# GpSimd's second scan input in a buffer of its own behind product 0, and a projection stage that loads ahead and works by halves

### Which function is being tuned?

```python
xz = x @ in_proj_w.T                       # x: group-normalized
xi, z = split(xz)
xc = silu(depthwise_conv3x3(xi) + conv_b)  # 192 channels
xs = four scan orders of xc
dts, B, C = split(x_proj(xs))
delta = softplus(dt_proj(dts) + dt_b)
h = exp(delta * A) * h + delta * xs * B    # 16 states a channel, along 4096 tokens
y = sum over states of h * C, + Ds * xs
y = layernorm(y summed over the four orders) * ln_w + ln_b
x = x + (y * silu(z)) @ out_proj_w.T       # the projection stage
```

### What was edited?

GpSimd makes the input of a group's eighth state behind product 0 into a buffer of its own, `bup`, and no longer in place behind product 4; that of the seventh stays in place behind product 3. The second delta u moves from behind product 18 to behind product 21, and `brep` for the next window is loaded behind state 21 of the window before, not at state 1 of its own. To make room for `bup` the taps of only one layer are kept: `tapw` is halved, `wx` gets a buffer of its own, and where the layer switches (three times) the weights are loaded again and multiplied anew. The projection stage's first loads are issued 8 ticks before the other engines begin it, and TensorE's steps take one half of the channels a tick, with the later steps of the other engines moved by one or two ticks (ScalarE's from 12, 17, 22 and 26 to 13, 19, 24 and 28, VectorE's from 24 and 37 to 26 and 38, GpSimd's from 27 to 29).

```diff
+        bup = sb("bup", [128, T])
...
-        tapw = sb("tapw", [XROWS, 2 * TAPS * D])
+        tapw = sb("tapw", [XROWS, TAPS * D])
+        wx = sb("wx", [CH, 2, D])
...
+        def post_lead(overlapped):
+            return X_LEAD if overlapped else 0
@@ SyncE, pre @@
+                if switched(j):
+                    sp.wait_ge(cu_p, C8 * UNITS * done.pre)
+                    sp.dma_start(tap, a[("L0_", "L1_")[l] + "conv_w"].partition_broadcast(CH)).then_inc(tap_in, 16)
@@ SyncE, post: after the first loads (the other engines: before their ticks) @@
+                for _ in range(post_lead(overlapped)):
+                    yield
...
-                        if s == 22:
+                        if s == 23:
                             sp.wait_ge(pv_p, m + 1)
@@ SyncE, scan @@
+            load_b(0)
             load_u(1)
...
                     if i == 1:
-                        load_b(w)
                         load_c(NQ - 1, w)
...
+                        if i == 21:
+                            load_b(w + 1)
@@ TensorE, post @@
-                        if overlapped and s in SUM_AT:
-                            i = SUM_AT.index(s)
+                        at = s - s % 2
+                        h = s % 2
+                        if overlapped and at in SUM_AT:
+                            i = SUM_AT.index(at)
...
-                        if s == 15:
+                        if s in (15, 17):
+                            h = (s - 15) // 2
...
-                        if s == 20:
+                        if s in (21, 22):
...
-                        if s == 35:
+                        if s in (35, 36):
@@ VectorE, scan @@
-                    dve.wait_ge(bup_g, 2 * G + i % 2 + 1)
-                    dve.tensor_tensor_scan(hs[:, n % RH, :], slot(n), dur[:, 2 * (G % 2) + i % 2, :], init,
+                    dve.wait_ge(bup_g, 2 * G + 2 - i % 2)
+                    dve.tensor_tensor_scan(hs[:, n % RH, :], slot(n), bup[:, :] if i % 2 else dur[:, 2 * (G % 2), :], init,
@@ GpSimd, scan @@
             def input_on_pool(n):
                 w, G, j = n // NT, n // GT, n % 2
-                pool.wait_ge(bu_v, others(n - 2) + 1)
-                if n % NT == GT - 2:
+                if n % NT == GT - 1:
                     pool.wait_ge(brep_in, 16 * (w + 1))
                 v = dur[:, 2 * (G % 2) + j, :]
-                pool.tensor_tensor(v, v, brep[:, :], ALU.mult).then_inc(bup_g, 1)
+                if j:
+                    pool.wait_ge(du_in[G % 2], 32 * (G // 2 + 1))
+                    after(pool, scan_v, n - GT + 1)
+                    to = bup[:, :]
+                else:
+                    pool.wait_ge(bu_v, others(n - 2) + 1)
+                    to = v
+                pool.tensor_tensor(to, v, brep[:, :], ALU.mult).then_inc(bup_g, 1)
...
-                    if i % GT in (3, 4):
+                    if i % GT == 0:
+                        input_on_pool(w * NT + i + 7)
+                    if i % GT == 3:
                         input_on_pool(w * NT + i + 3)
-                    if w + 1 < W and i in (17, 18):
-                        delta_u(i - 17, w + 1)
+                    if w + 1 < W and i in (17, 21):
+                        delta_u((i - 17) // 4, w + 1)
```

More of the change, by code:

```diff
@@ L282, in build_program @@
         brep = sb("brep", [128, T])
+        bup = sb("bup", [128, T])
         carry = sb("carry", [128, NT])
         sd = sb("sd", [128, 4096])
-        tapw = sb("tapw", [XROWS, 2 * TAPS * D])
-        tap = tapw[0:CH, :].rearrange("p (l t d) -> p l t d", l=2, t=TAPS)
+        tapw = sb("tapw", [XROWS, TAPS * D])
+        tap = tapw[0:CH, :].rearrange("p (t d) -> p t d", t=TAPS)
+        wx = sb("wx", [CH, 2, D])
         dtw = tapw[XD:XROWS, 0:2 * K * D].rearrange("p (l k d) -> p l k d", l=2, k=K)
@@ L344, in build_program @@
         pp = sd[0:CH + 1, 3936:4032]
-        convb = dtr[0:CH, :, :].rearrange("p r t -> p (r t)")[:, 0:2 * TAPS * D].rearrange("p (l t d) -> p l t d", l=2, t=TAPS)
         durf = dur[:, :, :].rearrange("p r t -> p (r t)")
-        wx = durf[0:CH, 0:2 * D].rearrange("p (l d) -> p l d", l=2)
         selb_f = durf[0:CH, 384:896].rearrange("p (q n) -> p q n", q=NQ)
@@ L423, in build_program @@
         x_in = sem("x_in")
+        tap_in, tap_v = sem("tap_in"), sem("tap_v")
         st_v = sem("st_v")
@@ L497, in landed, with switches, switched @@
             return (one, size * (m + 1)) if overlapped else (of_lane[c % LANES], size * (c // LANES + 1))
+        def switches(j):
+            return sum(order[n][1] != order[n - 1][1] for n in range(1, j + 1))
+        def switched(j):
+            return j > 0 and order[j][1] != order[j - 1][1]
         def x_lead(job, overlapped):
@@ L517, in _ @@
                 load(wz[:, l, :], a[p + "in_w"][:, D:2 * D])
-                load(convb[:, l], a[p + "conv_w"].partition_broadcast(CH))
+                if l == 0:
+                    load(tap, a[p + "conv_w"].partition_broadcast(CH))
                 load(cb[:, l, :], a[p + "conv_b"][:, :])
@@ L801, in pre @@
                                 pe.wait_ge(gn_v, 4 * done.pre + 4)
+                                after(pe, tap_v, switches(j))
                             after(pe, ev_a, U - 1)
@@ L804, in pre @@
                         if t < TAPS:
-                            mm = pe.matmul(bank, tap[:, l, t, h * CH:(h + 1) * CH],
+                            mm = pe.matmul(bank, tap[:, t, h * CH:(h + 1) * CH],
                                            xb[:, c * ROWS + t // 3:c * ROWS + t // 3 + ROWS, t % 3:t % 3 + SIDE],
@@ L839, in post @@
-                        if s == 15:
-                            if overlapped:
+                            if h == 0:
+                                pe.wait_ge(arrived, n)
+                                if i == 0:
+                                    after(pe, px_v, through(m, c, overlapped))
+                            v = buf[:, h, :]
+                            if l == 0 and k in (1, 3):
+                                v = v.rearrange("p (w r) -> p r w", r=ROWS)
+                            mm = pe.matmul(ps[0:CH, bank + h, :], eye[:, :] if k < K else dg[:, l, h, :], v,
+                                           start=(i == 0), stop=(i == K))
@@ L841, in post @@
+                            if h == 1:
+                                mm.then_inc(sm_p, 1)
+                        if s in (15, 17):
+                            h = (s - 15) // 2
+                            if h == 0 and overlapped:
                                 pe.wait_ge(ys_a, m + 1)
-                            else:
+                            elif h == 0:
                                 pe.wait_ge(yt_v, c + 1)
                                 after(pe, px_v, through(m, c, overlapped))
-                            for h in range(2):
-                                pe.matmul(ps[0:CH, bank + h, :], cen[:, :], lane(c, overlapped).ys[:, h, :], start=True, stop=False)
-                                mm = pe.matmul(ps[0:CH, bank + h, :], crs[:, :], lane(c, overlapped).ys[:, 1 - h, :], start=False, stop=True)
@@ L848, in post @@
-                            mm.then_inc(ct_p, 1)
-                        if s == 20:
[L850 to L853, removed]
-                        if s == 35:
[L855 to L858, removed]
+                            pe.matmul(ps[0:CH, bank + h, :], cen[:, :], lane(c, overlapped).ys[:, h, :], start=True, stop=False)
@@ new lines, in post @@
+                            mm = pe.matmul(ps[0:CH, bank + h, :], crs[:, :], lane(c, overlapped).ys[:, 1 - h, :], start=False, stop=True)
+                            if h == 1:
+                                mm.then_inc(ct_p, 1)
+                        if s in (21, 22):
+                            h = s - 21
+                            if h == 0:
+                                pe.wait_ge(xc_a, m + 1)
+                            mm = pe.matmul(ps[0:CH, bank, :], o192[:, :], lane(c, overlapped).zq[:, h, :], start=(h == 0), stop=(h == 1))
+                            if h == 1:
+                                mm.then_inc(pv_p, 1)
@@ L859, in post @@
+                        if s in (35, 36):
+                            h = s - 35
+                            if h == 0:
+                                pe.wait_ge(pg_g, m + 1)
+                            mm = pe.matmul(ps[0:CH, bank + 1, :], wo[:, l, h, :], lane(c, overlapped).ys[:, h, :], start=(h == 0), stop=(h == 1))
+                            if h == 1:
+                                mm.then_inc(pj_p, 1)
                     yield
@@ L1110, in post @@
                         v = lane(c, overlapped)
-                        if overlapped and s == 12:
+                        if overlapped and s == 13:
                             act.wait_ge(sm_p, 5 * m + 5)
@@ L1114, in post @@
                             act.activation(v.ys[:, :, :], ps[0:CH, v.bank:v.bank + 2, :], ACT.Identity).then_inc(ys_a, 1)
```

(24 more changed lines are left out.)

### Where does the old version spend its time?

The page is one execution under the profiler, slowest core; times in us unless marked ns, Lnnn a source line. Parts: engine busy times, 40 slices in busy tenths (PEclk is TensorE's granted clock), DMA queues, the critical chain, the costliest instruction groups (busy, mean ns, idle before and its releaser), DMA issues.

```text
span 12058.5 us, 94250 instructions
## 1 busy us (share of the span) xinstructions
PE 8904.7 (74%) x26272; PEld 2246.7 (19%) x26272; DVE 10157.8 (84%) x6020; ACT 7059.9 (59%) x10794; POOL 9743.3 (81%) x4231
## 2 busy tenths in 40 slices
PE   6876677876779667778777777787677976777746
PEld 2211111211112111212112121122111221121112
DVE  3899988899889988889888897898888888888841
ACT  4665555664556555576556765566655665557726
POOL 3799988888888988888888887888888888888830
PEclk8875566865779567778677776787677976777756
DMA  4666688566776566556675668766677656655530
GB/s 98 138 140 127 132 145 147 141 133 135 147 146 147 133 142 162 135 124 153 151 165 131 126 147 147 143 142 137 132 148 150 142 131 153 146 142 125 122 97 6
DMA packets 1781576, 1630.40 MB, mean 135 GB/s; under 512 B 1323950, under 2 KB 1325264, under 8 KB 1781052
## 3 DMA queue, kind: packets, MB, share of 16 engines
q1 hardware_dynamic: 1781052, 1624.37, 62.0%
HBM read 624.25 MB, written 194.51 MB: 68 GB/s over the span
## 4 chain that ended last, share of the span: by engine, by line
issue 24%; POOL 19%; DVE 19%; PE 19%; ACT 8%; SPq 6%; DMA 5%; DVEq 0%; POOLq 0%; ACTq 0%
POOL pr L1593 12%; DVE ps L1501 8%; DVE hs L1516 8%; POOL dur L1601 4%; PE ps L836 3%; PE ps L1001 3%; SPq L702 3%; PE ps L805 3%; POOL us L1584 2%; DVE hs L1512 2%; PE ps L988 2%; ACT dec L1255 2%; DMA sd<-y_d 1%; PE ps L963 1%; PE ps L979 1%
## 5 line engine op out<-in xcount | busy, mean ns | idle before, releaser
L1593 POOL TENSOR_TENSOR pr<-hs,crep 128x1024 f32<-128x1024 f32 x3072 | 7190.3, 2353 | 1506.3 <-DVE hs L1516 956.4
L1516 DVE TENSOR_TENSOR_SCAN hs<-dec,carry,ps 128x1024 f32<-128x1024 f32 x1728 | 4054.2, 2346 | 233.8 <-ACT dec L1255 10.3
L988 PE MATMUL ps<-sbc,selb 96*128 96x512 bf16 x4608 | 1859.3, 496 | 2013.1 <-DVE hs L1516 1292.4
L1501 DVE TENSOR_TENSOR ps<-ps,dur 128x1024 f32<-128x1024 f32 x2304 | 2788.6, 1210 | 556.2 <-PE ps L988 420.1
L1255 ACT ACTIVATE dec<-dtr,ac 128x1024 f32<-128x1024 f32 x2304 | 2611.2, 1136 | 372.1 <-DVE hs L1516 371.6
L1001 PE MATMUL ps<-pr,red 128*32 128x512 f32 x12288 | 2290.0, 828 | 79.7 <-POOL pr L1593 73.8
L1262 ACT ACTIVATE carry<-hs 128x1 f32<-128x1 f32 x2304 | 457.3, 199 | 2688.8 <-DVE hs L1516 2311.4
L1601 POOL TENSOR_TENSOR dur<-dur,brep 128x1024 f32<-128x1024 f32 x768 | 1805.9, 2351 | 124.1 <-DMA brep<-bc_d 110.4
L1512 DVE TENSOR_TENSOR_SCAN hs<-ps,carry,dur 128x1024 f32<-128x1024 f32 x576 | 1342.4, 2337 | 330.3 <-POOL dur L1601 247.9
L1516 DVE TENSOR_TENSOR_SCAN hs<-dec,zero,ps 128x1024 f32<-128x1024 f32 x576 | 1351.2, 2346 | 82.2 <-ACT dec L1255 11.0
L805 PE MATMUL ps<-xb,tapw 96*96 96x512 f32 x2304 | 1200.1, 643 | 37.9 <-ACT sd L1091 35.5
(11 more groups left out here) (220 smaller groups left out, 6883.4 us busy)
## 6 DMA issues: line engine op xcount, KB each, us to landing
dtr<-de SPq DMA_DIRECT2D x768, 512.0 KB, 8.0
dur<-us SPq DMA_DIRECT2D x768, 512.0 KB, 8.6
crep<-bc_d SPq DMA_DIRECT2D x512, 512.0 KB, 5.4
ust<-u_d SPq DMA_DIRECT2D x256, 384.0 KB, 6.7
y_d<-yst SPq DMA_DIRECT2D x768, 128.0 KB, 4.4
sd<-y_d SPq DMA_DIRECT2D x448, 192.0 KB, 5.1
brep<-bc_d SPq DMA_DIRECT2D x128, 512.0 KB, 5.8
u_d<-sd SPq DMA_DIRECT2D x64, 384.0 KB, 3.1
```

What stands on the lines that cost most here:

```text
L988: mm = pe.matmul(ps[:, SLOT + 2 * (n % RS) + hf, :], selb[:, i % GT // 2, :], sbc[:, w % 2, B * hf:B * (hf + 1)], start=True, stop=True)
L1501: dve.tensor_tensor(slot(n), slot(n), dur[:, 2 * (G % 2) + i % 2, :], ALU.mult).then_inc(bu_v, 1)
L1516: dve.tensor_tensor_scan(hs[:, n % RH, :], dec[:, others(n) % RD, :], slot(n), init, ALU.mult, ALU.add).then_inc(scan_v, 1)
L1593: pool.tensor_tensor(pr[:, n % RP, :], hs[:, n % RH, :], crep[:, q, :], ALU.mult).then_inc(prod_g, 1)
```

### How fast was the old version?

| | before |
|---|---|
| median of 3 runs | 12069.41 us |
| profiled execution, own time | 12060.41 us |
| its span | 12058.5 us |
| VectorE busy | 10157.8 us (84%) |
| GpSimd busy | 9743.3 us (81%) |
| TensorE busy (matmuls) | 8904.7 us (74%) |
| ScalarE busy | 7059.9 us (59%) |
| mean granted TensorE clock | 0.726 of full speed |

### What happened to the run time?

Faster: a run takes 4.1% less time than it did.

The kernel after takes 11565.64 us (median of 4 runs, 11548.44 to 11575.86), the kernel before 12068.14 us in the same runs: a ratio of 0.9586, 95% interval 0.9558 to 0.9614, or 502 us less.

A forecast was written before the change was run, and what follows sets the result against it. VectorE was taken to set the scan stage's pace, with GpSimd close behind. The sum was 12069 - 250 (GpSimd's inputs) - 100 (TensorE's steps and lead) + 40 (other waits) = 11760 us, range 11580 to 11930 us.

The forecast's parts named there:

- 250 us from GpSimd's inputs: Scan stage: the earlier second input and brep load give back 250 of VectorE's 360.8 us of waits for GpSimd's inputs.
- 100 us from TensorE's steps: Projection stage beside the scan: eight ticks of lead and half steps give back 100 us; VectorE waits 420.1 us for fills.
- 40 us that should come back as other waits: Scan stage: about 40 us of the gain returns as other waits, since GpSimd and TensorE have little slack.
- The way to slower: Scan stage: early input delays products 1 to 3, first input 2.35 us late in half the windows; 12220 us, chance 0.06.

### Why was the prediction wrong in size?

**The main cause.** The forecast was 11760 us, the measured time 11565.64 us, 502 us less than before. The direction was right and the largest cause was named: VectorE, which sets the pace of the scan stage, no longer waits for the inputs that GpSimd makes for a group's seventh and eighth state (the first and the second input below). These waits went from 360.8 to 10.5 us. The scan side of the change alone (early second input, later delta product, `brep` a window earlier), with the projection stage as before, took 11782.41 us against 12079.11 us, 297 us of the 502. The delta product moved by itself gave 159 us and took the waits in a window's third group from 186 to 14 us, those in the first two only from 174 to 166 us. The whole change with the delta product alone put back left 5 us in the first two groups and 110 us before the first input of the third, and lost 110 us of time. So both moves are needed; what `brep` a window earlier adds to the early input was not tried apart.

**The step that failed: the sum ended with the scan stage.** It had two gains, 250 us from GpSimd's inputs and 100 us from TensorE's steps and the earlier loads, both in the scan stage, and no term for the tail of 515.8 us behind the last scan, though the change moves steps there too. The tail fell by 87.7 us, nearly half of the 194 us by which the forecast was too high. Neither the earlier loads nor TensorE's half steps are needed for that: with only two of VectorE's places moved in the tail (normalizing from tick 24 to 26, addition from 37 to 38) and all else as before, the tail took 432.4 us and the kernel 11982.52 us, 97 us less. In the tail a new chunk starts every 13 ticks, so the old places 11, 24 and 37 fell on the same tick: VectorE's program then had the addition for the chunk two back, the normalizing of the chunk one back, and only then the sum of the new one. The addition waited about 15 us for TensorE, whose output step stands behind a step on the chunk one back, so that chunk had to come nearly to its normalizing before the new sum could begin. One chunk ran after the other, 23.8 us each. With the sum first, two chunks overlap and an addition follows the last by 10.8 us; up to 4 of the 13 us are TensorE's own steps, which became shorter as its granted clock in a chunk rose from 0.64 to 0.84. The trace of before held the clue: 111.4 of the 133.7 us that VectorE waited before that addition lay in the tail.

**Too small: 250 us from GpSimd's inputs.** The scan side alone gave 282 us in the scan stage's profile, net of 60 us that came back as waits for fills. The forecast had left 110 us of the waits in place as GpSimd's delay by side work; 49.6 us stayed with this side alone and 10.5 us with the whole change. An input that is made 15 us early is not late when GpSimd is held up for a few: none of the waits left stands before a second input.

**Right by itself, too small on top: 100 us from TensorE's steps and the lead.** The projection stage's side of the change gave 87 us of the scan stage by itself (11353.6 to 11266.1 us) and 127 us on top of the scan side (11071.7 to 10945.0 us). The lead, the 8 ticks by which the first loads are issued ahead, seems the smaller part: without it the change takes 35 us more, a difference near the scatter. It did save 58 us in the first windows of seven scans, but other windows gave 31 us of it back. Whether the half steps or the moved steps gave the rest stays open.

**Not seen on top: 40 us that should come back as other waits.** Some did come back with the scan side alone, where VectorE's waits for fills rose from 420.1 to 480.6 us, but the 282 us are already net of that. With both sides the waits for fills were 372.5 us, and the two together gave some 40 us more, not less, than the product of their ratios (0.9759 and 0.9857, product 0.9619, measured 0.9586), which is at the edge of the intervals. In the profiles, then, the forecast's error is 88 us for the tail, 32 and 27 us for the two gains, and 40 us for this term: 187 of the 194 us. The 32 and 27 us hang on the order in which the sides are added and are near the 24 us by which an untouched scan stage differed between two executions; only the tail is far beyond it.

**The way to slower** that was feared, the first input made late by the early second one, is real but needs the delta product in front: with that put back, 114.6 us of waits for GpSimd appeared, nearly all before the first input of the third group, and even then the kernel took 11675.26 us, 391 us less than before. The change avoids it by 1.5 us in a window without side work.

### What carries over to other kernels?

Where two engines take nearly the same time for a group of work, look at the place of each piece in the slower one's program, not only at its sum: a job that nobody waits for yet, moved behind one that somebody does, gave 159 us for two changed lines. When a schedule gives steps fixed ticks and starts a chunk every so many, reduce the ticks by that period: in this kernel's loop steps that fall on the same tick run oldest chunk first, and a step that waits then holds up the newest chunk (23.8 us a chunk, 10.8 us once the sum stood first). And when a change touches code that runs in two modes, give each mode its own term in the sum.

### What did the runs show of the hardware?

In the tail a VectorE operation with both tensors in SBUF took some 2 us longer when GpSimd ran beside it. The kernel before, its timeline (start, length): first a scan before GpSimd's first product, while GpSimd is idle, then the same pair of operations without and with GpSimd's product of the projection stage.

```profile
189.15 2.35 DVE L1516 TENSOR_TENSOR_SCAN hs<-dec,zero,ps 128x1024 f32<-128x1024 f32 x1 [8.82 <-ACT dec L1255]
191.57 2.36 POOL L1593 TENSOR_TENSOR pr<-hs,crep 128x1024 f32<-128x1024 f32 x1 [23.43 <-DVE hs L1516]
...
11565.81 1.41 DVE L1416 SCALAR_TENSOR_TENSOR dec<-dec,dsum,hs 96x512 f32<-96x512 f32 x2
...
11652.50 2.84 POOL L1559 TENSOR_TENSOR sd<-sd 96x1024 f32<-96x1024 f32 x1 [20.67 <-ACT sd L1128]
11653.17 3.37 DVE L1416 SCALAR_TENSOR_TENSOR us<-us,dsum,dec 96x512 f32<-96x512 f32 x2
```

The pair takes 1.41 us alone and 3.37 us beside GpSimd. In the scan stage, where the input and the scan take one of their tensors from PSUM, no such lengthening shows: the scan with GpSimd idle took 2.35 us, and the mean is 2346 ns for a scan and 1210 ns for an input with GpSimd busy 85% of the stage. The Trainium skill, SBUF — State Buffer, section "Who interferes with whom", says the same: a VectorE instruction with two SBUF inputs contends with a GpSimd instruction that reads SBUF, and one with at most one, outside the modes that use both ports, does not. The trace agrees, with the numbers above.
